# Values matmuls in two bursts per set, and both transposed halves of a set's last head copied by ScalarE

## The diff under test

The 64 values matmuls of a set are issued in two bursts of 32, in every second step, where they were issued in four of 16, one in each step. After the last step of a batch, the projection stands between the two bursts of the last set, as before. For the last head of each set the odd transposed half is copied by ScalarE, after the even one and before the exponential of that step; VectorE copies the odd halves of the other three. Two semaphores that counted even and odd copies now count ScalarE's and VectorE's.

```diff
+    BURSTS = 2
+    BURST_STEPS = HG // BURSTS
+    ACT_ONLY = HG - 1
...
+        def wait_taken(engine, b, kind, i):
+            s, hh = divmod(i, HG)
+            if kind == "even":
+                engine.wait_ge(act_taken, at(b, (HG + 1) * SETS, (HG + 1) * s + hh + 1))
+            elif hh == ACT_ONLY:
+                engine.wait_ge(act_taken, at(b, (HG + 1) * SETS, (HG + 1) * (s + 1)))
+            else:
+                engine.wait_ge(dve_taken, at(b, (HG - 1) * SETS, (HG - 1) * s + hh + 1))
...
+                def take_odd(i):
+                    s, hh = divmod(i, HG)
+                    act.wait_ge(turned, at(b, 2 * STEPS, 2 * i + 2))
+                    act.activation(probsT_of(s)[:, hh, TPH:NT, :].rearrange("p k q -> p (k q)"),
+                                   psum[:, ring_bank("odd", i), :], ACT.Copy).then_inc(act_taken, 1)
...
+                    if i >= T_LAG and (i - T_LAG) % HG == ACT_ONLY:
+                        take_odd(i - T_LAG)
                     if i < STEPS:
                         exponentiate(i)
...
-                    if i >= T_LAG:
+                    if i >= T_LAG and (i - T_LAG) % HG != ACT_ONLY:
                         take_odd(i - T_LAG)
...
-                        pe.wait_ge(even_taken, at(b, STEPS, HG * (s + 1)))
-                        pe.wait_ge(odd_taken, at(b, STEPS, HG * (s + 1)))
-                    tiles = range(NT)[part * NT // HG:(part + 1) * NT // HG]
+                        wait_taken(pe, b, "odd", HG * s + ACT_ONLY - 1)
+                        wait_taken(pe, b, "odd", HG * s + ACT_ONLY)
+                    tiles = range(NT)[part * NT // BURSTS:(part + 1) * NT // BURSTS]
...
-                    if part == HG - 1:
+                    if part == BURSTS - 1:
                         ins.then_inc(av_done, 1)
...
-                    if i >= AV_LAG:
-                        attend((i - AV_LAG) // HG, (i - AV_LAG) % HG)
+                    if i >= AV_LAG and (i - AV_LAG) % BURST_STEPS == 0:
+                        attend((i - AV_LAG) // HG, (i - AV_LAG) % HG // BURST_STEPS)
...
                 attend(SETS - 1, 0)
+                project(NT - 2)
                 attend(SETS - 1, 1)
-                project(NT - 2)
-                attend(SETS - 1, 2)
-                attend(SETS - 1, 3)
```

More of the change, by code:

```diff
@@ L521, in layer_norm_2 @@
         turned = sem(ctx, "turned")
-        even_taken = sem(ctx, "even_taken")
-        odd_taken = sem(ctx, "odd_taken")
+        act_taken = sem(ctx, "act_taken")
+        dve_taken = sem(ctx, "dve_taken")
         recip_ready = sem(ctx, "recip_ready")
@@ L772, in take_even @@
                     act.activation(probsT_of(s)[:, hh, 0:TPH, :].rearrange("p k q -> p (k q)"),
-                                   psum[:, ring_bank("even", i), :], ACT.Copy).then_inc(even_taken, 1)
+                                   psum[:, ring_bank("even", i), :], ACT.Copy).then_inc(act_taken, 1)
+                def take_odd(i):
[3 more added lines that the diff above has]
+                                   psum[:, ring_bank("odd", i), :], ACT.Copy).then_inc(act_taken, 1)
                 def exponentiate(i):
@@ L868, in take_odd @@
                     dve.tensor_copy(probsT_of(s)[:, hh, TPH:NT, :].rearrange("p k q -> p (k q)"),
-                                    psum[:, ring_bank("odd", i), :]).then_inc(odd_taken, 1)
+                                    psum[:, ring_bank("odd", i), :]).then_inc(dve_taken, 1)
                 def reciprocals(s):
@@ L1032, in wait_ring @@
                     kind, n = ring[position - RING]
[L1033 to L1036, removed]
+                    if kind in ("even", "odd"):
+                        wait_taken(pe, b, kind, n)
                     elif kind == "recip":
```

## The computation

```python
def reference(x, adj, ...):            # x (8, 1024, 256), adj (1024, 1024), f32
    def _L1_gnn_ref(x, adj, Wq, bq, Wk, bk, Wv, bv, Wo, bo):   # H = 8 heads of HD = 32
        q = (x @ Wq + bq).reshape(b, n, H, HD)   # k and v alike
        scores = jnp.einsum('bqhd,bkhd->bhqk', q, k) / sqrt(HD)
        scores = scores + (1.0 - adj)[None, None] * -1e9
        attn = softmax(scores, axis=-1)
        out = jnp.einsum('bhqk,bkhd->bqhd', attn, v).reshape(b, n, d)
        return out @ Wo + bo
    x = layernorm(x + (einsum('nm,bmd->bnd', adj, x) @ weight + bias))
    x = layernorm(x + _L1_gnn_ref(x, adj, ...))
    return x
```

## Where the time went without the edit

| | |
|---|---|
| time, median of 3 runs | 1618.47 us (1617.93 to 1619.49) |
| profiled execution: its own time is its span | 1617.2 us |
| TensorE matmul busy | 1543.8 us (95%) |
| VectorE busy | 1256.5 us (78%) |
| ScalarE busy | 1049.3 us (65%) |
| granted TensorE clock, mean | 0.984 |
| L1021 scores, matmul | x1024, mean 449 ns |
| L1048 transposes of probabilities | x4096, mean 272 ns |
| L1069 values matmul | x8192, mean 278 ns |
| L855 VectorE mask and extreme, 128x1024 | x512, mean 1232 ns |
| L868 VectorE odd copy, 128x512 | x512, mean 680 ns |
| L779 ScalarE exponential, 128x1024, and its read of the sum | x512, mean 1116 ns and 192 ns |
| L772 ScalarE even copy, 128x512 | x512, mean 592 ns |

### Profiler output for the unedited kernel

One profiled execution on the slowest core, in us unless ns is written; L12 is line 12 of the kernel. 1 busy time (PEld: TensorE's weight loads), 2 busy tenths in 40 slices (PEclk: granted clock), 3 DMA queues, 4 the chain that ended last, 5 costly groups with the idle time before them and its releaser, 6 DMA issues.

```text
span 1617.2 us, 42825 instructions
## 1 busy us (share of the span) xinstructions
PE 1543.8 (95%) x15936; PEld 1229.9 (76%) x15936; DVE 1256.5 (78%) x2548; ACT 1049.3 (65%) x1880; POOL 296.8 (18%) x429
## 2 busy tenths in 40 slices
PE   8999996999989999999899989999999999999996
PEld 7888885777867787777677777777777777777775
DVE  5543344998779887998699869996998699968996
ACT  4222112887578766876688758875887588757874
POOL 6223321110211012200220022002210210021001
PEclk9999998999999999999999999999999999999999
DMA  5113135400170008000710063004400350025000
GB/s 198 53 56 101 52 104 130 106 2 2 45 193 2 2 5 231 4 2 2 179 59 2 2 152 86 2 2 124 114 2 2 91 147 2 2 61 149 2 2 28
DMA packets 64717, 101.14 MB, mean 63 GB/s; under 512 B 7536, under 2 KB 50160, under 8 KB 64496
## 3 DMA queue, kind: packets, MB, share of 16 engines
q1 hardware_dynamic: 61040, 88.76, 20.2%
q0 software_dynamic: 3456, 9.44, 2.4%
HBM read 31.07 MB, written 16.78 MB: 30 GB/s over the span
## 4 chain that ended last, share of the span: by engine, by line
PE 72%; DMA 3%; SPq 3%; DVE 3%; issue 2%; ACT 1%; DVEq 0%; ACTq 0%; POOL 0%
PE psum L1048 26%; PE psum L1021 20%; PE psum L1069 18%; PE psum L981 4%; PE psum L990 3%; DMA k_parts<-probsT 3%; SPq L611 3%; PE psum L958 1%; DVE psum L855 1%; PE psum L1055 1%; DVE probsT L821 1%; ACT probsT L738 0%; ACT x L738 0%; ACT probs L779 0%; DVE stats L833 0%
## 5 line engine op out<-in xcount | busy, mean ns | idle before, releaser
L855 DVE CUSTOM_DVE_ANT_0 psum<-psum,mask 128x1024 f32<-128x1024 f32 x512 | 630.8, 1232 | 137.0 <-PE psum L1021 123.9
L779 ACT ACTIVATE probs<-psum,far 128x1024 f32<-128x1024 f32 x512 | 571.4, 1116 | 183.8 <-DVE far L855 181.3
L1048 PE MATMUL psum<-ident,probs 128*128 128x128 f32 x4096 | 531.6, 272 | 0.0
L1048 PEld LDWEIGHTS psum<-ident,probs 128*128 128x128 f32 x4096 | 476.8, 140 | 63.0 <-issue 2.2
L1021 PE MATMUL psum<-k_parts,q_parts 96*128 96x512 f32 x1024 | 376.7, 449 | 37.4 <-DMA k_parts<-probsT 26.9
L868 DVE COPY probsT<-psum 128x512 f32<-128x512 f32 x512 | 348.2, 680 | 12.4 <-PE psum L1048 12.4
L1069 PE MATMUL psum<-probsT,v 128*32 128x128 f32 x8192 | 326.5, 278 | 1.6 <-DVE fT_hi L882 0.7
L772 ACT ACTIVATE probsT<-psum 128x512 f32<-128x512 f32 x512 | 303.1, 592 | 27.5 <-PE psum L1048 22.2
L1021 PEld LDWEIGHTS psum<-k_parts,q_parts 96*128 96x128 f32 x1024 | 155.8, 190 | 141.9 <-issue 119.2
L1069 PEld LDWEIGHTS psum<-probsT,v 128*32 128x32 f32 x8192 | 193.4, 109 | 83.0 <-issue 72.1
L693 POOL TENSOR_TENSOR recip_wide<-recip,ones 128x128 f32<-128x128 f32 x128 | 51.3, 401 | 732.5 <-DVE recip L873 732.5
(11 more groups left out here) (89 smaller groups left out, 1552.1 us busy)
## 6 DMA issues: line engine op xcount, KB each, us to landing
k_parts<-probsT SPq DMA_DIRECT2D x96, 128.0 KB, 3.4
q_parts<-q_staged SPq DMA_DIRECT2D x96, 128.0 KB, 2.6
k_parts<-x SPq DMA_DIRECT2D x96, 128.0 KB, 2.5
q_parts<-probsT POOLq DMA_DIRECT2D x72, 128.0 KB, 4.6
xin<-in_x SPq DMA_DIRECT2D x8, 1024.0 KB, 6.7
x_rows<-h SPq DMA_DIRECT2D x8, 1024.0 KB, 8.7
x<-x_rows SPq DMA_DIRECT2D x8, 1024.0 KB, 8.0
h<-x_rows SPq DMA_DIRECT2D x8, 1024.0 KB, 5.5
```

The lines of the kernel that those rows point to most:

```text
L779: act.activation(probs[:, i % 2], slot(i), ACT.Exp, bias=far[:, i:i + 1], scale=-1.0, accum_out=sums[:, i // HG, i % HG:i % HG + 1]).then_ ...
L855: dve.tensor_tensor_reduce(slot(i), slot(i), mask[:, i // HG % NT, :], 1.0, FAR, ALU.add, ALU.min, far[:, i:i + 1]).then_inc(masked, 1)
L1048: ins = pe.transpose(psum[:, ring_bank(kind, i), t * P:(t + 1) * P], probs[:, i % 2, kt * P:(kt + 1) * P], ident[:])
```

## A guess before measuring

The prediction took TensorE to bound the attention steps; 60 us from merges less about 8 us for late exponentials gave 1566 us, with a range of 1551 to 1588 us.

## Timing with the edit

New time over old: 0.9605, so faster.

| | before | after |
|---|---|---|
| time, median | 1618.98 us (1617.93 to 1621.28, 4 runs) | 1555.70 us (1554.06 to 1556.72, 4 runs) |
| ratio after / before | | 0.9605, 95% interval 0.9594 to 0.9617 |
| span of the profiled execution | 1617.2 us | 1551.9 us |
| TensorE matmul busy | 1543.8 us | 1467.3 us |
| VectorE busy | 1256.5 us | 1161.2 us |

A count first, which the reader needs from here on: each values matmul is an f32 matmul and leaves two records in this trace. The kernel issues 32 of them per set (8 key tiles by 4 heads), and the trace shows 64. The "16", "32" and "64" of the rows, of the front and of the prediction are records; durations are not touched by this.

The account below looks back on a forecast made before the run.

Parts of the forecast that it names:

- the 240 merges: Two merges of values-matmul runs a set, in 15 of 16 sets of each of 8 batches: 60 us saved.
- TensorE as the bound: In the attention steps TensorE sets the time: busy 95% of the span, its rows following without a wait in the steady stretch.
- 0.25 us for a merge: On TensorE, merging two runs of 16 values-matmul records into one of 32 should return 0.25 us.
- The exit term: Two runs of 16 values-matmul records take 1.14 us, one of 32 takes 1.01 us: 0.13 us saved per merge.
- The entry term: Going from eight transposes into values matmuls costs 0.12 us: 0.97 us, against 0.85 us before another 128-row matmul.
- the 1.54 us that were forecast: TensorE time that a step without values matmuls was said to need.
- 8 us given back as ScalarE's exponential comes late: In the step pair with ScalarE's additional copy, a short step waits about 0.15 us a set; about 8 us in all.
- The strongest way to the other side: ScalarE's added 0.59 us copy lands wholly in the exponential wait, 120 sets: 71 us, giving 1629 us; slower had chance 0.04.
- VectorE loses one copy a set, and isn't the limit: VectorE is relieved of one 0.69 us copy a set and does not bound the kernel; no gain was counted.
- The unevenness of the steps: With long and short steps in turn, ScalarE has about 4 us per pair; the pair with added copies needs about 4.3.

## Review

### Why the prediction was right in the whole, and wrong in several terms

**The main cause.** Each switch from 128-column matmuls to the 32-column values matmuls and back costs TensorE 0.33 us beyond the matmuls themselves. The change takes away two such switches in each of 120 sets, and 1618.98 us became 1555.70 us. It needs its second part for that: with the values matmuls in two bursts and VectorE still copying all four odd halves, the kernel took 1595.69 us. Measured by itself: with three additional matmuls put between the values matmuls instead of ahead of them, the same work took 127.6 us more, 0.332 us for each of 384 switches. In the changed kernel's own timeline a pair of steps takes 3.89 us instead of 4.22.

This agrees with the Trainium skill, TensorEngine Tiling (Array Packing), section Tiling Modes, Key Properties: "Mode switching requires drain". The 0.33 us for a switch there and back is this case's measurement. No run shows the drain itself: the runs don't tell tile shape from every other difference between the two kinds of matmul; they show that the price goes with the alternation and not with the matmuls themselves.

**The sum came out by luck in part.** The forecast was 60 us for the merges less 8 us for late exponentials, 52 us in all and 1566 us; measured were 63.3 us and 1555.70 us, inside the range of 1551 to 1588 us. At 0.33 us each the 240 merges are worth 79 us, 19 more than forecast, and about 16 us went into waits, most of which the forecast did not name. The two errors partly cancel.

**TensorE as the bound: right.** It was busy 95% of the span before and after, and a regular set fell from 8.55 to 7.90 us, twice the 0.33 us of a merge.

**0.25 us for a merge: right in mechanism, too small.** The exit term (two runs of 16 records against one of 32, 0.13 us) was exact. The entry term was 0.12 us, taken as 0.97 - 0.85 us from transposes followed by another 128-row matmul elsewhere in the trace. In the place itself, eight transposes followed by scores take 0.80 us and not 0.85, so the term is 0.17 us; the scores behind them take 0.55 us instead of 0.57. In sum 0.32 to 0.33 us. The 240 merges were said to give 60 us; inside the batches 68.4 us were gained. For the same reason a step without values matmuls takes 1.36 us of TensorE, not the 1.54 us that were forecast.

**8 us given back as ScalarE's exponential comes late: too large.** It was put at 0.15 us a set. In a regular set nothing was lost: ScalarE became fuller (busy 1049.3 to 1097.1 us), and after the added copy and the reciprocals' copy it still ended the next exponential 0.25 us before the scores that need it. One exponential a batch came late, by 0.26 us in seven of the eight batches, about 2 us in all; in the matmuls' own rows the wait stayed at 8.5 us. The strongest way to the other side, all of the 0.59 us copy landing in that wait and 1629 us, did not come about.

**"VectorE loses one copy a set, and isn't the limit": this step failed, though it didn't cost the forecast.** The moved copy was booked as worth nothing. With two bursts a set and VectorE copying all four odd halves, the kernel took 1595.7 us (ratio 0.9838) and a regular set 8.29 us; with both parts the ratio is 0.9605. So the moved copy carries 2.3% of the time. By its share (78%) VectorE was rightly called free; by its order it was not: its copy of the last head's odd half stands behind a 1.23 us mask operation, the ring bank it frees is wanted in the short step that the bursts have made, and TensorE lost 0.39 us a set. ScalarE takes that copy early enough. In the changed kernel the same wait for a copy of VectorE is left once a batch, 2.4 us in all. With the copy moved and the four bursts kept the kernel took 1629.6 us (ratio 1.0051): there the steps are long enough, a regular set takes 8.55 us as before, and the move brings nothing; the 8 us lost lie between the batches, most of them in the wait for the keys' DMA.

**What stands against the gain and was not in the sum.** The stretches between the batches took 4.5 us more, though they hold one short run of values matmuls less each: TensorE's wait for the keys' DMA there grew from 26.9 to 36.6 us, and the first burst of a batch's last set waited for ScalarE's new copy, 2.4 us in all. Why the keys land later wasn't tested.

**The unevenness of the steps, which the prediction feared at two bursts, is real at one.** With a single burst of all the set's values matmuls the kernel took 1617.7 us and a regular set 8.77 us: TensorE's matmuls waited 53.9 us for exponentials, against 8.5 us, and its weight loads 104.5 us, against 21.3. In this kernel two score slots bridge a burst of 1.01 us, and not one of 1.88 us.

### What to carry to other kernels

Where small packed matmuls alternate with full-width ones, read the price of the alternation from starts in the timeline (here 0.33 us there and back) and merge the small ones, as far as the buffers between the engines can bridge the gap that a longer burst leaves: two bursts gained 4%, one burst gained 0.2%. When the steps become uneven, look beyond busy shares for each consumer's place in its engine's order: a buffer released by a copy that stands behind a long operation can take back more than half of the gain. Test the parts of such a change together as well as singly, since here the bursts alone gave 26 us, the moved copy alone cost 8 us, and both gave 63 us.

### What the runs showed of the hardware that was not expected

- The price of a switch to the 32-column matmuls and back did not depend much on the neighbours: 0.33 us between transposes and scores, and 0.332 us around a lone f32 128x128 matmul. In the timeline about 0.13 us lies in leaving and 0.17 to 0.20 us in filling and entering. The split is less firm than the sum: eight transposes take 0.80 us to the start of scores, but 0.87 us to the start of another 128x128 matmul, against 0.97 us to values matmuls.
- An f32 128x128x128 matmul took about 0.22 us and two records; a transpose of the same size took about 0.11 us and one (three such matmuls more, six records, made a set 0.66 us longer, and eight transposes take 0.87 us to the next 128x128 matmul).
- A copy moved from one engine to another, without any effect on the steps themselves (8.55 us a set), came with 13.5 us more between the batches and a keys' DMA that landed in 4.2 us instead of 3.4. On the same chip the wait was 31.1 us, and the landing 3.6 us, with the bursts and without the moved copy. With the three additional matmuls ahead of a burst, and the copy moved as well, the wait was 26.6 us again, but that run was on another chip, so whether the moved copy is the cause stays open.
